# Rotary rotation by partition halves, separate waits for the constants, bf16 decay parts and more banks for the last batch in a three-stage block

### Which function is being tuned?

```python
x = x + deltanet(layernorm(x))          # 8 heads of 16, two decaying states per head, ends with its own layernorm
x = x + ffn(layernorm(x))               # x @ sign(weight).T
x = x + attention(layernorm(x))         # 16 heads of 8, causal, rotary q and k
x = x + ffn(layernorm(x))
```

```python
def rotate_half(x):                     # last axis: the 8 features of one head
    x1, x2 = split(x, 2, axis=-1)
    return concatenate([-x2, x1], axis=-1)
q = q * cos + rotate_half(q) * sin      # the same for k
scores = einsum('bhsd,bhtd->bhst', q, k) / sqrt(8)    # then causal mask, softmax, times v
```

### What does the change do?

1. *Rotation by partition halves.* The weights and biases of q and k are reordered once (`wqk`, `bqk`), from features ordered by head to all first halves, then all second halves, so that in `BK_MID` partitions 0 to 63 hold the first halves of all heads and 64 to 127 the second. PE makes q and k only, one matmul each. DVE multiplies by cos as before, and by sin in two instructions of 64 partitions, each reading one half of the bank and writing the other half of `qkf`. The tables `cosT`, `sinT` are made in the same order. The spill to DRAM then writes its rows in order (`(d h) t`).
2. *Constants one by one.* `w` and `vec` are each loaded in two pieces; four semaphores take the place of `loaded`, and each engine waits for a piece just ahead of its first use. Making `sgn` moves from `setup_scan` to `setup_mid`.
3. *bf16 decay parts.* "pre" reads `lpart` (96 rows, the three bf16 parts) with a bf16 `sel`, and waits for `lpart2` where it waited for `l_ready`. The copy `lrow` goes. `lown` moves from DVE to ACT, as a step between `ktok` and the second half of `qM`; ACT's first `lpart` copy also waits for the last "pre" of the batch before.
4. *The last batch.* For batch 7 the maxima rotate over `BK_MAX`, `BK_E`, `BK_G` and `BK_Y`, and the scores over 5, 6 and `BK_MID`.
5. All five order strings are written anew (not shown). Among other things the column means come after the first exponents of batch 0, where they stood between its two halves.

```diff
-            sp.dma_start(cst[:, :], consts).then_inc(loaded, 16)
-            sp.dma_start(w[:, :], weights).then_inc(loaded, 16)
-            sp.dma_start(vec[:, :], vectors.partition_broadcast(P)).then_inc(loaded, 16)
-            sp.dma_start(cbf[:, :], consts_bf).then_inc(loaded, 16)
+            sp.dma_start(cst[:, :], consts).then_inc(consts_in, 16)
+            sp.dma_start(w[:, 0:W_OUT], weights[:, 0:W_OUT]).then_inc(front_in, 16)
+            sp.dma_start(vec[:, 0:V_BOUT], vectors[0:V_BOUT].partition_broadcast(P)).then_inc(front_in, 16)
+            sp.dma_start(cbf[:, :], consts_bf).then_inc(masks_in, 16)
+            sp.dma_start(vec[:, V_BOUT:], vectors[V_BOUT:].partition_broadcast(P)).then_inc(weights_in, 16)
+            sp.dma_start(w[:, W_OUT:], weights[:, W_OUT:]).then_inc(weights_in, 16)
...
-            pool.wait_ge(loaded, 64)
+            pool.wait_ge(consts_in, 16)
...
+                yield
+                act.wait_ge(lpart2, b + 1)
...
+                for q in range(NQ):
+                    ins = act.activation(lown[used, :, q, :], lpart[used, :, :], ACT.Copy, scale=rowm[used, 3 + q:4 + q])
+                ins.then_inc(lown_ready, 1)
...
                     if cp == 0:
-                        pe.wait_ge(l_ready, b + 1)
+                        pe.wait_ge(lpart2, b + 1)
...
-                            mm = pe.matmul(o[:, :, j, q, :], sel[:, q, j, :], lrow[:, 2 * cp:2 * cp + 2, :],
+                            mm = pe.matmul(o[:, :, j, q, :], sel[:, q, j, :], lpart[0:PARTS * QUAD, 2 * cp:2 * cp + 2, :],
                                            start=True, stop=True)
...
-                for n, col in enumerate((wqkv[:, 0:D], wrot[:, 0, :], wqkv[:, D:2 * D], wrot[:, 1, :])):
-                    yield
-                    if n == 0:
+                for side in range(2):
+                    yield
+                    if side == 0:
                         pe.wait_ge(turned_sb, b * 3 + 3)
                     else:
-                        pe.wait_ge(roped, b * 4 + n)
-                    pe.matmul(ps[:, BK_MID, :], col, midT[:, :], start=True, stop=True).then_inc(proj_qk, 1)
+                        pe.wait_ge(roped, b * 4 + 2)
+                    pe.matmul(ps[:, BK_MID, :], wqk[:, side, :], midT[:, :], start=True, stop=True).then_inc(proj_qk, 1)
...
-                        else:
-                            pe.wait_ge(max_done, f * NG + n)
+                        elif n >= len(banks):
+                            pe.wait_ge(max_done, f * NG + n + 1 - len(banks))
...
-                    if b * 4 * NE + n >= 2:
-                        pe.wait_ge(probs_ready, b * 4 * NE + n - 1)
+                    banks = score_banks(b)
+                    if n >= len(banks):
+                        pe.wait_ge(probs_ready, b * 4 * NE + n + 1 - len(banks))
...
-                        dve.wait_ge(proj_qk, b * 4 + 2 * side + n + 1)
-                        dve.scalar_tensor_tensor(dst[:, side, :], ps[:, BK_MID, :], bcol[:, 2 * n + side:2 * n + side + 1],
-                                                 table[:, :], ALU.add, ALU.mult).then_inc(roped, 1)
+                        dve.wait_ge(proj_qk, b * 2 + side + 1)
+                        for to, rows in moves:
+                            ins = dve.scalar_tensor_tensor(dst[to, side, :], ps[rows, BK_MID, :], bcol[rows, side:side + 1],
+                                                           table[rows, :], ALU.add, ALU.mult)
+                        ins.then_inc(roped, 1)
```

More of the change, by code:

```diff
@@ L440, in mid @@
                                 sp.wait_ge(stacked[f % RING], (f // RING + 1) * N_STACK)
-                        sp.dma_start(parts_dram[side, part].rearrange("d h t -> h d t"),
+                        sp.dma_start(parts_dram[side, part].rearrange("d h t -> (d h) t"),
                                      parts[:, part, side, :]).then_inc(spilled, 16)
@@ L634, in scan @@
                     act.wait_ge(lown_ready, b)
-                act.activation(lpart[0:PARTS * QUAD, :, :], decays[0:PARTS * QUAD], ACT.Copy).then_inc(lpart0, 1)
+                    act.wait_ge(pre_ps, b * 2)
+                act.activation(lpart[used, :, :], decays[used], ACT.Copy).then_inc(lpart0, 1)
                 yield
@@ L935, in mid @@
                     pe.wait_ge(wts_ready, 3)
-                    for n, src in enumerate((vec[:, V_QKV:V_QKV + D], vec[:, V_QKV + D:V_QKV + 2 * D],
-                                             brot[:, 0, :], brot[:, 1, :])):
-                        mm = pe.transpose(ps[:, BK_MID, n * P:(n + 1) * P], src, ident)
+                    for n in range(2):
+                        mm = pe.transpose(ps[:, BK_MID, n * P:(n + 1) * P], bqk[:, n, :], ident)
                     mm.then_inc(bias_ps, 1)
@@ L970, in maxima @@
             def maxima(b):
+                banks = max_banks(b)
                 for f in (2 * b, 2 * b + 1):
@@ L1143, in setup_scan @@
                 dve.tensor_scalar(epsc[:, :], rowm[:, 2:3], DEN_EPS, None, ALU.mult)
+                cols = midT[used, D:D + HJ].rearrange("p (h j) -> p j h", j=J)
+                for q in range(NQ):
+                    dve.tensor_scalar(sel[:, q, :, :].rearrange("p j (h d) -> p j h d", d=DH),
+                                      cols.unsqueeze(3).broadcast_to([PARTS * QUAD, J, H, DH]), rowm[used, q:q + 1], None,
+                                      ALU.mult)
                 dve.tensor_scalar(rowm[:, 3:5], rowm[:, 0:2], -1.0, None, ALU.mult).then_inc(scan_set, 1)
@@ L1270, in scan @@
                 yield
-                if b > 0:
-                    dve.wait_ge(pre_ps, b * 2)
-                dve.tensor_copy(lrow[:, :, :], decays[0:QUAD]).then_inc(l_ready, 1)
-                yield
                 dve.wait_ge(lpart1, b + 1)
                 dve.tensor_tensor(lpart[third, :, :], lres[third, :, :], lpart[third, :, :], ALU.subtract).then_inc(lpart2, 1)
-                yield
-                dve.wait_ge(lpart2, b + 1)
-                if b == 0:
-                    dve.wait_ge(scan_set, 1)
-                else:
-                    dve.wait_ge(e_ps, b * 8)
-                used = slice(0, PARTS * QUAD)
-                for q in range(NQ):
-                    ins = dve.tensor_scalar(lown[used, :, q, :], lpart[used, :, :], rowm[used, 3 + q:4 + q], None, ALU.mult)
-                ins.then_inc(lown_ready, 1)
                 for cp in range(2):
@@ L1413, in mid @@
                 yield from norm_stats(s, x2, mn, var_mid)
+                lower, upper = slice(0, P // 2), slice(P // 2, P)
                 for side in range(2):
-                    for n, (dst, table) in enumerate(((rope1, cosT), (qkf, sinT))):
+                    for n, (dst, table, moves) in enumerate(((rope1, cosT, ((slice(0, P), slice(0, P)),)),
+                                                             (qkf, sinT, ((lower, upper), (upper, lower))))):
                         yield
```

183 lines of the change are left out of this document (108 added, 75 removed).

### What did one profiled run look like?

How to read it: one execution, slowest core, us unless ns; L and a number is a source line. 1 busy time by engine, 2 the same in 40 slices (tenths; PEclk the granted TensorE clock), 3 DMA queues, 4 the chain that set the end, 5 groups by cost and what they waited for, 6 DMA issues and landing times.

```text
span 779.4 us, 17611 instructions
## 1 busy us (share of the span) xinstructions
PE 687.1 (88%) x6737; PEld 394.5 (51%) x6768; DVE 566.8 (73%) x1579; ACT 420.7 (54%) x884; POOL 190.3 (24%) x231
## 2 busy tenths in 40 slices
PE   3676877789999999999999999999999988987885
PEld 2444535445555666565656555646564544434323
DVE  5675773788977979898889778987898778457302
ACT  2534452445676568556855567466846553452561
POOL 4241441244033302431323224221223100001000
PEclk9689696799999999999999999999999999699986
DMA  3000017000450144005400450044005302330000
GB/s 103 0 2 1 15 47 117 0 16 3 86 93 2 39 80 77 1 10 105 82 2 24 85 87 2 9 102 71 2 16 104 63 8 50 54 57 16 16 1 15
DMA packets 20646, 32.38 MB, mean 42 GB/s; under 512 B 3017, under 2 KB 17993, under 8 KB 18249
## 3 DMA queue, kind: packets, MB, share of 16 engines
q1 hardware_dynamic: 20562, 31.25, 21.0%
HBM read 22.46 MB, written 8.39 MB: 40 GB/s over the span
## 4 chain that ended last, share of the span: by engine, by line
PE 63%; DVE 18%; DMA 6%; ACT 6%; issue 4%; SPq 1%; POOL 0%; DVEq 0%; ACTq 0%; POOLq 0%
PE ps L983 9%; PE ps L1023 9%; PE ps L1008 7%; DVE mrow L1452 6%; PE ps L772 5%; PE ps L965 4%; DMA ks<-scratch 4%; PE ps L843 3%; PE ps L985 3%; PE ps L870 3%; PE ps L819 3%; PE ps L1010 3%; PE ps L767 2%; DVE am L1300 2%; PE ps L890 2%
## 5 line engine op out<-in xcount | busy, mean ns | idle before, releaser
L1452 DVE TENSOR_REDUCE mrow<-ps 128x1 f32<-128x384 f32 (+3 forms) x352 | 224.1, 637 | 100.2 <-PE ps L985 97.6
L738 ACT ACTIVATE pT<-ps 128x512 f32<-128x512 f32 (+1 forms) x352 | 187.9, 557 | 130.2 <-PE ps L1010 127.2
L983 PE MATMUL ps<-ks,qs 72*128 72x512 bf16 (+3 forms) x512 | 142.7, 311 | 23.7 <-DVE mrow L1452 18.4
L1008 PE MATMUL ps<-qs,ks 75*128 75x256 bf16 (+3 forms) x512 | 134.2, 309 | 2.7 <-ACT pT L738 1.8
L983 PEld LDWEIGHTS ps<-ks,qs 72*128 72x128 bf16 x512 | 50.0, 98 | 109.3 <-DVE mrow L1452 84.5
L985 PE MATMUL ps<-cbf 128*128 128x128 bf16 x512 | 101.7, 224 | 0.0
L1023 PE MATMUL ps<-pT,va 128*32 128x512 f32 (+3 forms) x1024 | 98.9, 462 | 3.0 <-ACT pT L738 2.8
L1010 PE MATMUL ps<-cbf 128*128 128x128 bf16 x512 | 99.5, 224 | 0.0
L532 POOL TENSOR_TENSOR spread<-state,cst 128x144 f32<-128x144 f32 x112 | 48.6, 455 | 180.4 <-DVE state L1329 143.6
L1008 PEld LDWEIGHTS ps<-qs,ks 75*128 75x128 bf16 x512 | 50.9, 100 | 70.2 <-ACT pT L738 29.9
L520 POOL TENSOR_TENSOR xe<-lpart,hot 96x1024 bf16<-96x1024 bf16 x32 | 61.0, 1909 | 56.2 <-DVE lpart L1276 56.2
(11 more groups left out here) (194 smaller groups left out, 1134.7 us busy)
## 6 DMA issues: line engine op xcount, KB each, us to landing
ks<-scratch SPq DMA_DIRECT2D x48, 192.0 KB
scratch<-parts SPq DMA_DIRECT2D x48, 128.0 KB, 2.3
qs<-scratch SPq DMA_DIRECT2D x32, 128.0 KB
qs<-scratch SPq DMA_DIRECT2D x16, 192.0 KB
x<-x SPq DMA_DIRECT2D x8, 256.0 KB, 3.1
qs<-scratch SPq DMA_DIRECT2D x32, 64.0 KB
out<-xk SPq DMA_DIRECT2D x8, 256.0 KB, 2.4
qs<-mT SPq DMA_DIRECT2D x48, 8.0 KB
```

The lines of the kernel that those rows point to most:

```text
L738: act.activation(pT[:, c0:c0 + m, P_OFF[kt]:P_OFF[kt] + width], ps[:, BK_SC[n % 2], 0:m * width].rearrange("p (m n) -> p m n", n=width), A ...
L983: pe.matmul(o, qs[0:K_MAX, f % RING, h, qt * P:(qt + 1) * P], ks[0:K_MAX, f % RING, h, 0:width], start=True, stop=False, skip_group_check= ...
L1008: pe.matmul(o, ks[0:K_ALL, place, h, kt * P:(kt + 1) * P], qs[0:K_ALL, place, h, kt * P:T], start=True, stop=False, skip_group_check=True)
L1452: dve.tensor_reduce(mrow[:, qt, h0:h0 + m], ps[:, BK_MAX, 0:m * width].rearrange("p (m k) -> p m k", k=width), AX.X, ALU.max).then_inc(max ...
```

### How long did it take before?

| | us |
|---|---|
| median of 3 runs | 784.66 (783.12 to 786.89) |
| the profiled execution | 781.32 |
| its span, first to last instruction | 779.4 |
| busy in the span: PE / DVE / ACT / POOL | 687.1 / 566.8 / 420.7 / 190.3 |
| mean granted TensorE clock, share of full speed | 0.937 |

### What was predicted before the run?

PE was taken as the bound from 180 to 640 us, with chain latency before and PE-DVE exchanges after. Savings of 2.5 + 2 + 0.2 + 1.5 + 2.5 + 1 + 14 + 7 = 30.7 us off 784.7 gave 754.0, range 738 to 774.

### Did it help?

Run time went down by 3.9%.

The changed kernel takes 753.12 us (median of 4 runs, 750.59 to 756.45) beside 783.89 us for the kernel before on the same chip: ratio 0.9605, 95% interval 0.9557 to 0.9652. The forecast was 754.0 us. The sum is right, but two of its terms are wrong by about as much in opposite directions, so that the total came out by luck; most of what follows is about that.

What follows compares the result with a forecast made beforehand.

Steps and rivals of the forecast that it cites:

- the full part: From 180 to 640 us, PE-bound: at most 20.2 us leave PE, times 0.7 gives 14 us saved, bounds 6 and 20.
- the last batch: From 676.43 us on: four banks and denser attention at 0.93 us a group save 7 us, bounds 0 and 13.
- Rival A: Another engine takes over: DVE and hops bind the full part, attention's pace the end; 14 us saved, 770.7 us, chance 0.23.
- the means behind the exponents: Batch 0: column means come later in PE's order, so ACT waits less for the second exponents; 2 us saved.
- `pre` of batch 2: Start: bf16 "pre" takes 4 us on the chain, of which 2.5 us are counted as saved.
- batch 0's rotation: Start: old chain 99.83 to 107.04 us, new one 6.7 us plus waits; 1 us counted as gained.
- half of 27.0 us, 13.5 at most: Full part: two of four rotation matmuls go from line 965, taking at most 13.5 us off PE.
- no change in its load: Rotation on DVE: 1.5 us a batch added, 1.4 taken away, so its load stays the same.
- 6.7 us forecast at most: Full part, batches 4 to 7: bf16 "pre" at 0.5 us a batch for 8.7 us saves at most 6.7 us.
- Rival D: The change doesn't tell: the new orders lose by stalls what the matmuls save; 784 us, chance 0.05.
- rival C: The clock falls: PE with gaps gets a mean clock of 0.90 in the full part; 802 us, chance 0.05.
- B: Everything counts: PE stays the bound to the end and maxima are hidden; 45 us saved, 740 us, chance 0.12.

Runs made afterwards that it cites:

- doubled projections: Changed kernel with each of the two projections of a batch issued twice, back to back: 765.08 us.
- lighter reductions: Changed kernel with DVE's reductions of the maxima reading only the first 32 keys of each head: 728.3 us.

### Why was the prediction right in sum and wrong in its parts?

**What the forecast said would show.** The records of the projection (28 for 56 in the full part), the first maxima 7.0 us earlier, the clock at 1.00 in the full part and denser maxima at the end came as said; the 7.0 us are one draw of a start that varies. In the last batch the reductions stand like this (timeline of DVE; before, 1.24 us apart):

```profile
661.55 0.69 DVE L1491 TENSOR_REDUCE mrow<-ps 128x4 f32<-128x512 f32 x1 [0.24 <-PE ps L1023]
662.57 0.69 DVE L1491 TENSOR_REDUCE mrow<-ps 128x2 f32<-128x512 f32 x1 [0.32 <-PE ps L1023]
664.56 2.85 DVE L1491 TENSOR_REDUCE mrow<-ps 128x2 f32<-128x512 f32 x5 [1.30 <-PE ps L1023]
```

PE busy over 95% held just so (441.99 of 462.81 is 95.5%), and hid that the stages had hardly come closer together.

**Luck in the sum.** Rival A gave 6 us to the first 180 us, 6 to the full part and 2 to the end. The first two came (7.05 and 5.75 us); with 2 us from the end the time would have been A's. The end brought 15.7 us, more than the forecast's upper bound of 13 for it. So the 754 us were met because 8 us too many for the full part and 9 us too few for the last batch cancel.

**The start.** Right in place: POOL's first root at 6.98 us was forecast as "about 7". The waits gave 2.6 us of the 3.4 by which the first `am` came earlier (37.28 to 33.92). So the means behind the exponents, for which I took 2 us, have 0.7 us at most: the ACT wait of the earlier trace rows did not all pass on. The first maxima came 7.0 us earlier, as forecast; but the same code put them at 121.6 to 127.3 us in five traces (122.2 in this one, 129.2 before), so that the match is in part luck. The 2.5 us counted for `pre` of batch 2 are not to be seen: half 0 is no further ahead (7.05 us) than the first maxima were. In batch 0's rotation the forecast set the old chain to end with the last matmul at 107.04 us and left out DVE's last read, while it counted that read in the new chain, so its 1 us was not like with like.

**The rotation on PE.** The step "half of 27.0 us, 13.5 at most" is about right, and so is its mechanism: 12.5 us by the doubled projections. I then multiplied by 0.7, PE's share of the chain, and that was not the error either: what is put on PE counts at about 0.9 to 1.

**The rotation on DVE.** Here the first wrong term lies: "on DVE the change adds 1.5 us a batch and takes away 1.4: no change in its load". DVE's busy time did stay the same in the full part, though not by that sum: by lines the halves add 9.7 us there, and `lrow` and `lown` take 4.8 away, as an operation of `lown` has a mean of 0.32 us there and not the 0.52 of the earlier trace rows; the other lines make up for the difference in small amounts. And the load was not the thing to look at. What went was work beside the chain: no piece of the chain of before, from 180 to 640 us, is `lrow` or `lown`. What came stands on the chain: L1460 has 37 pieces and 25 us of the new chain, where the old one had 4 pieces and 2.8 us of the same reads (L1422). Without the split the full part was 6.6 us shorter; I had that at 0. The earlier trace rows could not have told this: between two projections the chain of before runs mostly through other work on PE and not through DVE's reads.

**`pre`.** Mis-sized: 6.7 us forecast at most, 8.6 by its own lines and 11.3 by the length of the stretch when it was undone. Five batches and not four have it there. The slip of 0.5 us a batch for two steps of 0.40 would have made the forecast 5.5, further off still.

**The full part summed.** From these runs PE's relief should have brought 12.5 + 11.3 - 6.6 = 17 us. It brought 5.75. So rival A was right about this part, with its 6 us, and partly about the reason: with lighter reductions PE's idle time is back at 10.0 us, so what it got more by the change goes with DVE's work. But A's picture, a DVE that becomes the bound, fails on the doubled projections, which DVE didn't hide. What fits both is that PE and DVE now take turns in many places, so each one's work on the chain counts; this is a reading and no run tests it alone. About 11 us of lost gain stay open, give or take several, as each of the three prices is a difference of two traces of a stretch that varies by up to 7 us. Each undo was made under orders laid out for the changed kernel, and the orders of before show how much a layout is worth (17.7 us); whether the new order is that much less tight than the old one was to its own code, or `lown` on ACT has a share, no run here separates. The orders of single engines were not exchanged, nor was `lown` moved back.

**The orders.** Rival D was given 0.05 and did not come: the new orders don't lose what the edits save. But its mechanism, an engine held up in front of a step that comes later than the order assumes, fits what the old orders do with the new code, and that is the largest effect of the case: with them the code is worth 3.5 us, within 0.5%. I had treated the five new orders as a risk, and not as a part of the change with a price of its own.

**The last batch.** Four steps of that sum can be checked.

| step | forecast | measured |
|---|---|---|
| first maxima of half 14 to the first scores of batch 7 | 41.2 to 34 | 33.6 (659.96 to 693.54) |
| its 44 groups | 43.2 to 41 | 37.5 (to 731.04) |
| half 12 to half 13 | 2 us lost | 33.96 to 30.10 |
| closing chain | not counted | 18.5 to 19.9 |

The first is right to half a microsecond. The pace of attention is 0.85 us a group and not 0.93, for which the forecast named no row. The third was wrong in sign, because the clock of 0.66 from 660 to 680 us, which I used only for rival C, was also a loss that denser work could win back. Half 12 to half 13, before and after (13 records more on PE, and still 4.2 us less of its time):

```profile
641.74:675.70 33.96, 29.78 (x195) 14.63 (x196) 22.08 (x51) 12.22 (x23) 1.01 (x1) 0.80 0.30 56
628.94:659.04 30.10, 25.59 (x208) 13.59 (x212) 23.67 (x53) 13.39 (x26) 2.27 (x2) 1.00 0.37 76
```

That is rival C read the other way round, and I had not priced it. Before that drop PE's waits were many and short, from 640 to 665 us none over 0.8 us, where the prediction had spoken of waits between bursts.

**Clock and rivals B and C.** The clock in the full part stayed at 1.00, with PE idle 20.8 us of it, so C did not come. B's 45 us would have needed the full 20 us there.

### What carries over to other kernels?

Price work by where it stands and not by its engine's load. DVE's busy time was the same here, and yet 7.5 us taken off the reads of the projections' bank gave 6.6 us, while 101 us taken off its reductions gave 14.6; and work added on PE cost about its full length, even with PE idle 20 us. A static order is part of the change and has a price of its own: the same edits gave 3.5 us with the old orders and 31 us with new ones, and the new orders with one bank for the last maxima were 34 us behind, by one execution. Before one credits the edits or the orders, the new orders have to run on the old code as well, which is missing here. A fall of the clock in a stretch with waits is a loss that denser work can win back, so it belongs in the sum.

### What did the runs show of the hardware that was not expected?

PE's clock fell in the end of the changed kernel to 0.87 and then 0.54 although no single wait of PE between half 15 and the last matmul was longer than 1.1 us, and stayed at 0.98 when those waits were filled with four or five matmuls of 384 columns. In the closing chain the fillers cost nothing that the trace shows: each set (0.81 us) ended by the time at which the step behind it could start.

POOL could start at 10.4 us when it waited for all of six loads, and at 9.6 when it waited for four with the same contents, in one trace of each: splitting the loads helps the first user and holds up whoever needs them all.
